# New instruction lists for an adaLN transformer block: more idle transposes, a third split buffer, gates over weights

## The diff under test

- The lists of all engines are put into a new order. The banks of several steps move with it, and some steps change engine (both normalisations of batches 0 and 1 on VectorE, `q_scaled(1)` on VectorE, `h2_scale`, `h2_sub` and part of the `hid_` steps between VectorE and GpSimd).
- `keep_warm` is called for 276 transposes in place of 128. Most of the added ones stand in pairs between the scores of all four batches.
- `kv_hi` and `kv_lo` have three buffers in place of two.
- `tanh_g` and `silu_g` lie over `w_mod` and `w_ff` in place of own memory.
- The weights' quantisation begins with chunk 1, whose load is first in the queue; the gates' steps stand ahead of the first split.
- Feed-forward of batch 0 ends (down projection included) between the scores of batch 3, and `mix` of batch 3 starts before the last scores.

```diff
-        kv_hi = [sb(f"kv_hi{i}", [128, 2, T], F32R) for i in range(2)]
-        kv_lo = [sb(f"kv_lo{i}", [128, 2, T], F32R) for i in range(2)]
+        kv_hi = [sb(f"kv_hi{i}", [128, 2, T], F32R) for i in range(3)]
+        kv_lo = [sb(f"kv_lo{i}", [128, 2, T], F32R) for i in range(3)]
...
-        tanh_g = sb("tanh_g", [128, 2, FF])
-        silu_g = sb("silu_g", [128, 2, FF])
+        tanh_g = w_mod[:, 0:2 * FF].rearrange("p (a n) -> p a n", a=2)
+        silu_g = w_ff[:, 0:2 * FF].rearrange("p (a n) -> p a n", a=2)
...
 TensorE, from the start to the first scores of batch 1
-            keep_warm(16, 3)._wait_ge(make_ident_done, 1); keep_warm(8, 2)
-            x_transpose(0)._wait_ge(dve_normalise1_done, 1); pe.wait_ge(w_mod_loaded, 16)
-            condition()._wait_ge(condition_silu_done, 1); keep_warm(8, 3); keep_warm(2, 3)
...
-            kv_proj(2)._wait_ge(dve_h_out_done, 1); scores(0, 6)._wait_ge(exps_done, 1)
-            scores(0, 5)._wait_ge(exps_done, 2); q_proj(2); scores(0, 4)._wait_ge(exps_done, 3)
-            x_transpose(3)._wait_ge(pool_normalise1_done, 3); scores(0, 7)._wait_ge(exps_done, 4)
-            scores(0, 10)._wait_ge(exps_done, 5); q_proj(1)._wait_ge(dve_q_out_done, 1)
-            scores(0, 9)._wait_ge(exps_done, 6); ff_transpose(0)._wait_ge(ff_rescale_done, 1)
-            pe.wait_ge(v_lo_done, 3); kv_proj(3)._wait_ge(act_h_out_done, 3); scores(0, 11)._wait_ge(exps_done, 8)
-            scores(0, 8); scores(0, 14)._wait_ge(exps_done, 9); keep_warm(10, 6)
+            keep_warm(16, 4)._wait_ge(make_ident_done, 1); keep_warm(2, 4); keep_warm(2, 5); keep_warm(2, 1)
+            keep_warm(10, 0); keep_warm(8, 0); pe.wait_ge(w_mod_loaded, 16)
+            condition()._wait_ge(condition_silu_done, 1); x_transpose(0)._wait_ge(dve_normalise1_done, 1)
+            gates_ps()._wait_ge(w_gates_loaded, 16); keep_warm(2, 2); keep_warm(2, 2); keep_warm(2, 2)
...
+            kv_proj(2)._wait_ge(act_h_out_done, 3); scores(0, 6)._wait_ge(exps_done, 4); scores(0, 5)
+            keep_warm(2, 7); scores(0, 11)._wait_ge(exps_done, 5); keep_warm(2, 7); keep_warm(2, 7)
+            scores(0, 8)._wait_ge(exps_done, 6); keep_warm(2, 7); keep_warm(2, 7)
+            scores(0, 10)._wait_ge(exps_done, 7); ff_transpose(1); scores(0, 15)._wait_ge(exps_done, 8)
+            keep_warm(2, 1)._wait_ge(exps_done, 9); keep_warm(2, 1); keep_warm(2, 1); keep_warm(2, 1); scores(0, 9)
+            keep_warm(2, 0)._wait_ge(exps_done, 10); keep_warm(2, 0); scores(0, 12)
...
 VectorE, at the end
-            hid_add(3, 0)._wait_ge(hid_magic_done, 8); hid_sub(3, 0)._wait_ge(dve_hid_add_done, 6); hid_sub(3, 1)
-            hid_rescale(3, 0)._wait_ge(dve_hid_sub_done, 3); dve.wait_ge(out_stored[0], 16)
-            residual2(2)._wait_ge(down_proj_done, 6); residual2(1); gate_down_weights(3)
+            hid_add(3, 1)._wait_ge(hid_magic_done, 7); residual2(1); dve.wait_ge(out_stored[0], 16)
+            residual2(2)._wait_ge(down_proj_done, 6); hid_sub(3, 1)._wait_ge(dve_hid_add_done, 3)
+            hid_sub(3, 0)._wait_ge(pool_hid_add_done, 5); hid_rescale(3, 1)._wait_ge(dve_hid_sub_done, 2)
+            hid_rescale(3, 0)._wait_ge(dve_hid_sub_done, 3); gate_down_weights(3); dve.wait_ge(out_stored[1], 16)
```

More of the change, by code:

```diff
@@ L43 @@
 MAGIC = 2.0 ** 22
[L47 to L54, removed]
+XT_BANK, KV_BANK = (6, 7, 4, 6), (6, 7, 4, 6)
+Q_BANK, MIX_BANK = (4, 5, 4, 5), (7, 7, 4, 5)
+H2T_BANK = (5, 7, 1, 0)
+DOWN_BANK = ((7, 7), (4, 4), (7, 7), (3, 5))
+GATE_BANK = ((6, 7), (6, 7), (6, 5), (1, 3))
+UP_BANK = ((4, 5), (5, 7), (2, 3), (5, 0))
+HIDT_BANK = ((4, 6), (3, 2), (0, 6), (4, 5))
+SILU_ON_ACT, X1_BY_PE = (), ()
+COND_BANK, GATES_BANK, FFW_BANK = 7, 5, (5, 7, 4)
 def adaln_block(nc, x, w_qkv, b_rows, columns, w_ffn, wmod, out):
@@ L159, in adaln_block @@
[L159 to L170, removed]
@@ L189, in adaln_block @@
[L189 to L194, removed]
+        dve_q_out_done, dve_q_scaled_done, dve_q_scaled_part_done, dve_residual1_done = (
+            sem(n) for n in ("dve_q_out_done", "dve_q_scaled_done", "dve_q_scaled_part_done", "dve_residual1_done"))
@@ new lines, in adaln_block @@
+        exps_done, ff_add_done, ff_exponent_done, ff_magic_done = (
+            sem(n) for n in ("exps_done", "ff_add_done", "ff_exponent_done", "ff_magic_done"))
+        ff_max_done, ff_recip_done, ff_rescale_done, ff_sub_done = (
+            sem(n) for n in ("ff_max_done", "ff_recip_done", "ff_rescale_done", "ff_sub_done"))
+        ff_y_done, first_stacks_done, gate1_done, gate_proj_done = (
+            sem(n) for n in ("ff_y_done", "first_stacks_done", "gate1_done", "gate_proj_done"))
+        gates_done, gates_ps_done, gates_signed_done, h2_exponent_done = (
+            sem(n) for n in ("gates_done", "gates_ps_done", "gates_signed_done", "h2_exponent_done"))
@@ new lines, in adaln_block @@
+        h2_magic_done, h2_max_done, h2_recip_done, h2_scale_done = (
+            sem(n) for n in ("h2_magic_done", "h2_max_done", "h2_recip_done", "h2_scale_done"))
+        h2_transpose_done, hidT_out_done, hid_exponent_done, hid_magic_done = (
+            sem(n) for n in ("h2_transpose_done", "hidT_out_done", "hid_exponent_done", "hid_magic_done"))
+        hid_max_done, hid_recip_done, hid_transpose_done, k_hi_done = (
+            sem(n) for n in ("hid_max_done", "hid_recip_done", "hid_transpose_done", "k_hi_done"))
@@ new lines, in adaln_block @@
+        k_lo_done, kv_proj_done, make_ident_done, max_one_done = (
+            sem(n) for n in ("k_lo_done", "kv_proj_done", "make_ident_done", "max_one_done"))
+        mean1_done, mean2_done, mix_done, normalise2_done = (
+            sem(n) for n in ("mean1_done", "mean2_done", "mix_done", "normalise2_done"))
+        one_bias_done, pool_ff_scale_done, pool_h2_add_done, pool_h2_rescale_done = (
+            sem(n) for n in ("one_bias_done", "pool_ff_scale_done", "pool_h2_add_done", "pool_h2_rescale_done"))
@@ new lines, in adaln_block @@
+        pool_h2_sub_done, pool_h2_y_done, pool_hid_add_done, pool_hid_rescale_done = (
+            sem(n) for n in ("pool_h2_sub_done", "pool_h2_y_done", "pool_hid_add_done", "pool_hid_rescale_done"))
+        pool_hid_scale_done, pool_hid_sub_done, pool_hid_y_done, pool_normalise1_done = (
+            sem(n) for n in ("pool_hid_scale_done", "pool_hid_sub_done", "pool_hid_y_done", "pool_normalise1_done"))
+        pool_q_scaled_done, pool_q_scaled_part_done, pool_residual1_done, pool_zero_k_done = (
+            sem(n) for n in ("pool_q_scaled_done", "pool_q_scaled_part_done", "pool_residual1_done", "pool_zero_k_done"))
@@ new lines, in adaln_block @@
+        pool_zero_select_done, q_proj_done, residual2_done, row_sums_inv_done = (
+            sem(n) for n in ("pool_zero_select_done", "q_proj_done", "residual2_done", "row_sums_inv_done"))
+        row_sums_inv_part_done, rstd1_pow_done, rstd2_pow_done, scale2_done = (
+            sem(n) for n in ("row_sums_inv_part_done", "rstd1_pow_done", "rstd2_pow_done", "scale2_done"))
+        scaled_norm2_done, scores_done, shift2_done, shift_and_scale_done = (
+            sem(n) for n in ("scaled_norm2_done", "scores_done", "shift2_done", "shift_and_scale_done"))
@@ new lines, in adaln_block @@
+        shifted_norm2_done, silu_done, stack_out_done, stats1_rows_done = (
+            sem(n) for n in ("shifted_norm2_done", "silu_done", "stack_out_done", "stats1_rows_done"))
+        stats2_rows_done, tanh_done, times_up_done, up_proj_done = (
+            sem(n) for n in ("stats2_rows_done", "tanh_done", "times_up_done", "up_proj_done"))
+        v_hi_done, v_lo_done, variance1_done, variance2_done = (
+            sem(n) for n in ("v_hi_done", "v_lo_done", "variance1_done", "variance2_done"))
@@ L196, in adaln_block @@
+        x_transpose_done, zero_bias_done, ident_zeroed, wd_T_copied = (
+            sem(n) for n in ("x_transpose_done", "zero_bias_done", "ident_zeroed", "wd_T_copied"))
         block = ctx.enter_context(nc.Block())
@@ L830, in h2_magic, with q_scaled, silu, times_up @@
                 return magic(h2_mag[:, :]).then_inc(h2_magic_done, 1)
-            def h2_sub(b):
-                return nc.vector.tensor_tensor(h2_r[:, :], h2_q[:, :], h2_mag[:, :], ALU.subtract).then_inc(dve_h2_sub_done, 1)
+            def q_scaled(b):
+                for a in range(2):
+                    done = nc.vector.tensor_tensor(
+                        diagonal(q_z[b % 2][:, a, :, :, :].rearrange("p g r j -> p g (r j)")),
+                        q_T[:, b, a, :].rearrange("p (g r j) -> p g r j", g=G, r=R),
+                        inv_sum[:, b, :, a].rearrange("p (g r) -> p g r", g=G).unsqueeze(3).to_broadcast([128, G, R, DH]), ALU.mult)
+                    first = done if a == 0 else first
+                done.then_inc(dve_q_scaled_done, 1)
+                return first
             def h2T_out(b):
                 return nc.vector.tensor_copy(h2_T[:, :], banks[:, H2T_BANK[b], 0:T]).then_inc(dve_h2T_out_done, 1)
```

(92 more changed lines are left out.)

763 lines of the change are left out of this document (336 added, 427 removed).

## The computation

```python
# x: 32 batches x 256 tokens x 128; 16 heads of 8
mod = (silu(c) @ wmod).reshape(32, 6, 1, -1)       # sa, ca, ga, sb, cb, gb; ga and gb kept at least 0.25 from zero
h = layernorm(x) * (1 + ca) + sa
q, k, v = (h @ W + b).reshape(b, heads, dh, t)     # for each of q, k, v
attn = softmax(einsum('bhdt,bhds->bhts', k, v) * temperature, axis=-1)
x = x + ga * einsum('bhdt,bhts->bhds', q, attn).reshape(b, t, d)
h = layernorm(x) * (1 + cb) + sb
# fp4_linear: both sides quantised to FP4 (E2M1) in blocks of 16, then multiplied
x = x + gb * fp4_linear(silu(fp4_linear(h, w_gate)) * fp4_linear(h, w_up), w_down)   # hidden 352
```

## Baseline

| what | before |
|---|---|
| time, median of 3 runs (lowest, highest) | 116.56 us (116.37, 116.59) |
| profiled execution: its own time, span of its slowest core | 117.42 us, 115.7 us |
| spans of the 8 cores | 111.7 to 115.7 us |
| busy: TensorE, VectorE, ScalarE, GpSimd | 101.1, 101.0, 79.8, 59.1 us |
| maxima of the scores (VectorE), 64 | 41.7 us, 678 ns each |
| exponentials (ScalarE), two of 64 | 33.8 and 33.9 us |
| idle transposes (128): two lines, 45 and 83 instructions | 12.0 and 17.9 us |
| chain that ended last: VectorE, TensorE, ScalarE, DMA | 52%, 23%, 10%, 5% |

### Profiler output for the unedited kernel

The page is one execution under the profiler, slowest core; times in us unless marked ns, Lnnn a source line. Parts: engine busy times, 40 slices in busy tenths (PEclk is TensorE's granted clock), DMA queues, the critical chain, the costliest instruction groups (busy, mean ns, idle before and its releaser), DMA issues.

```text
span 115.7 us, 2231 instructions; the slowest of 8 cores (111.7 to 115.7 us)
## 1 busy us (share of the span) xinstructions
PE 101.1 (87%) x699; PEld 70.6 (61%) x699; DVE 101.0 (87%) x265; ACT 79.8 (69%) x295; POOL 59.1 (51%) x95
## 2 busy tenths in 40 slices
PE   3969996979999999976999897999998895999780
PEld 3958685647787965564455564455554754768660
DVE  0889999799487899698999999999999999999940
ACT  3839686829777899999999999999990131333030
POOL 6893994940492020056240458997966647062210
PEclk9999997555555569999999999999999999999997
DMA  2992093605920069973960000000000001000021
GB/s 51 177 246 111 3 282 93 170 7 143 318 83 0 3 103 264 289 228 88 289 199 7 0 0 0 0 0 8 0 0 0 6 0 45 0 0 0 0 91 48
DMA packets 9479, 9.70 MB, mean 84 GB/s; under 512 B 886, under 2 KB 8824, under 8 KB 9468
## 3 DMA queue, kind: packets, MB, share of 16 engines
q1 hardware_dynamic: 9180, 9.43, 29.8%
q10 hardware_dynamic: 288, 0.13, 0.6%
HBM read 5.89 MB, written 3.68 MB: 83 GB/s over the span
## 4 chain that ended last, share of the span: by engine, by line
DVE 52%; PE 23%; ACT 10%; DMA 5%; issue 3%; SPq 2%; DVEq 0%
DVE neg_max L764 13%; ACT probs L576 5%; ACT probs L578 5%; PE banks L1147 4%; DMA b_raw<-b_rows 4%; PE banks L1086 3%; PE banks L1125 3%; DVE w_mag L657 3%; DVE hid L865 3%; PE banks L1121 3%; DVE hid_am L870 2%; DVE hid_q L894 2%; DVE hid_q L247 2%; DVE silu_g L851 2%; PE banks L1096 2%
## 5 line engine op out<-in xcount | busy, mean ns | idle before, releaser
L764 DVE TENSOR_REDUCE neg_max<-banks 128x2 f32<-128x512 f32 x64 | 41.7, 678 | 3.7 <-PE banks L1122 3.0
L576 ACT ACTIVATE probs<-banks,neg_max 128x256 f32<-128x256 f32 x64 | 33.8, 528 | 6.8 <-DVE neg_max L764 6.6
L578 ACT ACTIVATE probs<-banks,neg_max 128x256 f32<-128x256 f32 x64 | 33.9, 530 | 0.0
L1125 PE MATMUL banks<-v_stack,k_stack 128*128 128x256 f32 x48 | 18.5, 390 | 3.0 <-ACT probs L578 2.8
L1147 PE MATMUL banks<-probs,q_z 128*32 128x256 f32 x256 | 18.2, 392 | 0.4 <-POOL q_z L485 0.3
L1125 PEld LDWEIGHTS banks<-v_stack,k_stack 128*128 128x128 f32 x48 | 9.7, 201 | 13.7 <-ACT probs L578 11.7
L1067 PE MATMUL banks<-ident 128*128 128x128 f32 x83 | 17.9, 316 | 0.0
L578 ACT ACTIVATION_READ_ACCUMULATOR probs<-banks,neg_max 128x1 f32 x64 | 16.9, 264 | 0.0
L576 ACT ACTIVATION_READ_ACCUMULATOR probs<-banks,neg_max 128x1 f32 x64 | 16.5, 258 | 0.0
L1126 PE MATMUL banks<-v_stack,k_stack 128*128 128x256 f32 x48 | 13.9, 294 | 0.0
L1065 PE MATMUL banks<-ident 128*128 128x128 f32 x45 | 12.0, 290 | 1.8 <-POOL ident L342 1.8
(11 more groups left out here) (150 smaller groups left out, 222.9 us busy)
## 6 DMA issues: line engine op xcount, KB each, us to landing
split_dram<-kv_hi SPq DMA_DIRECT2D x6, 256.0 KB, 3.3
split_dram<-kv_lo SPq DMA_DIRECT2D x6, 256.0 KB, 4.1
v_stack<-split_dram SPq DMA_DIRECT2D x3, 512.0 KB, 5.0
k_stack<-split_dram SPq DMA_DIRECT2D x12, 128.0 KB, 3.5
mod_bc<-mod_dram SPq DMA_DIRECT2D x4, 256.0 KB, 7.0
x_in<-x SPq DMA_DIRECT2D x4, 128.0 KB, 3.7
w_ff<-w_ffn SPq DMA_DIRECT2D x2, 192.0 KB, 4.8
out<-out_t SPq DMA_DIRECT2D x3, 128.0 KB, 1.8
```

Of the source, the lines that this page charges most:

```text
L576: first = nc.scalar.activation(probs[p][:, h, 0, :], scores_of(j)[:, 0, :], ACT.Exp, bias=neg_max[:, p, n:n + 1], accum_out=row_sum[:, p, ...
L578: nc.scalar.activation(probs[p][:, h, 1, :], scores_of(j)[:, 1, :], ACT.Exp, bias=neg_max[:, p, n + 1:n + 2], accum_out=row_sum[:, p, h, 1 ...
L764: return nc.vector.tensor_reduce(neg_max[:, b % 2, 2 * j:2 * j + 2], scores_of(j), AX.X, ALU.max, negate=True).then_inc(max_one_done, 1)
L1125: first = nc.tensor.matmul(to[:, 0, :], k_stack[p][:, h, 0:128], v_stack[p][:, g, :], start=True, stop=True)
```

## Timing with the edit

Run time went up by 6.5%.

The changed kernel took 124.38 us (median of 4 runs, 123.55 to 125.74), the kernel before 116.47 us beside it: a ratio of 1.0655, with a 95% interval of 1.0596 to 1.0715. It is 7.9 us slower. (Runs in which the clock of single cores fell are left out of ratios, and where it fell in an experiment the spans of single cores are compared.) The span of a core, from its first to its last instruction, is about 2 us shorter than the time.

What follows compares the result with a forecast made beforehand. It took VectorE as the bound from 42 us on, and TensorE at a 0.51 clock from 18 to 42 us. Sum: 116.56 - 3 - 1.2 + 0.3 + 0.2 = 112.9 us, range 109.5 to 116.4 us.

Steps and rivals of the forecast that it cites:

- The idle transposes will hold the clock: First two batches, 18 to 42 us: clock near 2.4 GHz, VectorE closes about 3 of 4.07 idle us; minus 3 us.
- VectorE gets 1.6 us less work: VectorE's steps under the new lists: 1.6 us less work, 1.2 us worth time as it is full after 42 us; minus 1.2.
- The order was priced at nothing beyond that: Heads under the new lists: the forecast sum holds no term for ScalarE waiting because of the new order.
- The last chain stays, plus 0.3 us.: Kernel's end: rescale, transpose, copy, down projection and store stay, with both last rescales now on VectorE; plus 0.3 us.
- The added transposes delay some maxima, plus 0.2 us.: TensorE's queue: added idle transposes stand ahead of score products and delay some maxima; plus 0.2 us.
- The memory changes cost nothing.: Third split key/value buffer removes a wait VectorE could already fill; gates laid over weights cost nothing; no term in the sum.
- The strongest way to the other side: TensorE, 18 to 42 us: clock still falls, 148 more transposes ahead of scores delay maxima; 118 us; chance of slower 0.10.

## Afterwards

### Why the prediction was wrong

The prediction was 112.9 us (109.5 to 116.4); the changed kernel took 124.4 us. The main cause is where the new lists put the real work between head 24 and head 64. This stretch took 39.0 us before on the slowest core (39.0 to 41.2 us on all) and 50.1 us after on every core. The lists of before, with 82 idle transposes more between the heads and at a full clock, took 110.1 to 112.2 us per core; the changed kernel at a full clock took 119.8 to 122.9 us. Both reach head 24 at about 41.5 us, and head 64 at 81.1 and 91.7 us.

- **The idle transposes will hold the clock, and VectorE then closes 3 of its 4.07 idle microseconds from 18 to 42 us.** The clock was right. The granted clock in that stretch went from 0.51, near its 1.2 GHz level, to 1.00, the 2.4 GHz level. Without 126 of the transposes the mean clock fell to 0.86 to 0.89 and the changed kernel took 128.9 us, 4.5 us more. The Trainium skill, "TensorE: Matmul & The Clock Gate", section "What's actually happening", says that the slow level is the default and that activity lifts it; by that rule the transposes hold the clock, and these runs agree (1.00 with them, 0.86 to 0.89 without). The gain did not come as told. VectorE closed only 1.2 us (busy 21.10 in place of 19.93 us), yet head 24 came 4.7 us sooner. In the changed kernel this lead is not shown to be the clock's: without the 126 transposes, at a clock of 0.73 in that stretch, head 24 came as early (41.4 us). In the lists of before, 82 transposes more brought head 24 forward by 4.6 us.
- **VectorE gets 1.6 us less work, of which 1.2 us are worth time, since VectorE is full after 42 us.** This step failed. The work fell only from 101.0 to 100.3 us. VectorE was also the wrong engine to watch from 42 to 84 us: the row that the prediction used has it busy 39.71 of 42 us, and ScalarE 41.87. And "full" was taken as a property of the engine, when it was one of the old order: VectorE's idle time over the whole span rose from 14.7 to 21.6 us. Its work was counted as a total, though the lists moved it: between head 24 and head 64 it rose from 36.95 to 43.78 us, and the stretch had lasted only 39.0 us.
- **The order was priced at nothing beyond that: ScalarE was taken to go on through the heads as before.** This step failed, and it is the one in which the loss shows. Before, ScalarE was busy 41.87 of 42 us from 42 to 84 us, and had no wait that the profile lists there. After, it waited 8.8 us from 42 to 92 us, 6.3 us of them for maxima of VectorE and 2.5 us for gate projections. The new lists put three mix steps behind one score product (1.5 us of TensorE, while ScalarE needs 0.9 us for a head), both tanh ahead of exponentials whose maximum had been ready since 58.2 us and which began at 61.12 us, and a row of nine VectorE steps from 60.86 to 63.90 us with no maximum in it. The Trainium skill, "Perfetto Trace Analysis", section "Tensor Engine Instruction (MATMUL, LD_WEIGHTS)", calls ScalarE, VectorE and GpSimd strictly first in, first out in their execution queues. By that rule a ready step does not pass one that stands ahead of it; the trace agrees, with 61.12 us for exponentials that could have begun at 58.2 us.
- **The last chain stays, plus 0.3 us.** From the start of the last head to the end it was 30.2 to 30.5 us before. After, it was 30.2 us on the slowest core and 28.2 to 28.4 us on six of the eight. The step missed by 2 us on most cores, to the good side and far too little against the 11.1 us. On the slowest core 4.2 us passed from the end of the last addition to the end of the span, on another (core 0) 2.2 us; why is open.
- **The added transposes delay some maxima, plus 0.2 us.** About right for the changed kernel as far as head 24: without 48 of them it starts at 41.4 in place of 41.5 us. In the lists of before they may cost more: two cores that happened to keep a full clock took 108.4 and 109.1 us without the 82, and 25 took 110.1 to 112.2 us with them.
- **The memory changes cost nothing.** Right: three buffers and gates over weights in the lists of before gave 110.4 to 113.3 us per core at a full clock.
- **The strongest way to the other side** (clock still low, transposes in the way, 118 us) named neither the cause nor the size. That the idle transposes are not the cause is seen without them: four of the five longest steps from one head to the next behind head 24 (2.5, 2.3, 2.3 and 1.9 us) stay as they are, and the longest, 5.2 us, grows.

What stays open: how much of the 11.1 us is the 6.8 us of VectorE's work that was moved between the heads, and how much is the order of the steps there; and which single steps cost how much. Spreading batch 1's mix took the first stall away (1.8 us between heads 37 and 38 in place of 5.2) and brought a stall of 6.6 us behind a longer row of VectorE steps, 131.4 us in all; putting maxima into that row moved the stall to TensorE, behind a transpose that waited 7.9 us for GpSimd, 133.4 us; moving three steps only took 0.9 us off one wait and put 1.5 us onto the next, 124.8 us. In each of the three the stall moved on, as it would also if the amount of work between the heads set the time. The single clumps are seen in the trace; that they are the cause was shown for the lists as a whole, not for each of them.

### What to carry to other kernels

When a change rewrites the order of in-order engines, a sum of gains and costs of single steps does not price it. First ask whether the engine that paces the loop (here ScalarE, 0.9 us a head, with hardly a pause) still gets its next input in time at every head, and read its waits after the change. Then count each engine's work inside the loop, and not only in total: work that is moved from the end of a kernel into a loop with hardly a free microsecond lengthens the loop. Here VectorE's total hardly changed (101.0 and 100.3 us), while its part between head 24 and head 64 grew by 6.8 us. A local repair need not help: in all three tries here a stall that went at one place showed again at a later one. To judge new lists, compare them with the old ones at the same clock, and by the start of the n-th round of the loop.

### What the hardware showed

- Idle transposes can be nearly free and still not be enough. A pair advances TensorE's queue by 0.22 us in the changed kernel's timeline (pairs start at 61.75 and 61.97 us). With 82 more in the lists of before, 27 of 32 cores in four runs kept a clock of 0.985 or more, and five fell to 0.915 to 0.966; a core at 0.915 took 120.2 us beside others at 111.3 us. As the slowest of eight cores sets the time, the median was 121.3 us though most cores were some 2 us faster than before.
- Cores that run the same program fell to very different clocks: with these 82 transposes and the new memory layout, 0.877 (125.0 us) and 1.000 (112.4 us) in one run. In the profiled run of the kernel before, the clocks were 0.89 to 0.94 on all cores, and its times lay closer together (115.8 to 116.6 us in the four runs beside the changed kernel).
- The changed kernel held its clock best, at 0.986 or more on every core of four runs. It is also slower than all runs of the kernel before.
